# Seven GpSimd operations on 512 columns, each written as two on 256, in a four-layer graph kernel

## The edit

Five parts of GpSimd that hold seven operations on 512 columns for each sample (`finish_full` and `hid_low` run twice) are written with a loop over the two tiles of 256 columns. The parts keep their places in the timetable, and the semaphores that other engines wait for are raised by the last operation of each pair. In `out` the two multiplications now come first, then the two additions, and each addition waits for the multiplication of its own tile. VectorE's, ScalarE's and TensorE's instructions stay as they were.

```diff
--- before.py
+++ after.py
@@ -395,8 +395,9 @@
             def finish_full(half, s, n, before):
                 both = slice(2 * half, 2 * half + 2)
                 pool.wait_ge(full_elu, nth(n, 2, 1 + half))
-                pool.tensor_tensor(hid_t[s][:, both, :], hid_t[s][:, both, :], probs[s][:, 2 + half, :, :], ALU.add)\
-                    .then_inc(full_sum, 1)
+                for f in (2 * half, 2 * half + 1):
+                    add = pool.tensor_tensor(hid_t[s][:, f, :], hid_t[s][:, f, :], probs[s][:, 2 + half, f % 2, :], ALU.add)
+                add.then_inc(full_sum, 1)
 
             def finish(t, s, n, before):
                 pool.wait_ge(elu_ready[2], nth(n, 2, 1 + t))
@@ -405,9 +406,10 @@
 
             def hid_low_(i, s, n, before):
                 pool.wait_ge(hid_high_ready[i], nth(n, 2, 1))
-                half = slice(0, HT // 2)
-                pool.tensor_tensor(hid_low[s][:, half, :], hid_t[s][:, half, :], hid_high[s][:, half, :].bitcast(F32),
-                                   ALU.subtract).then_inc(hid_low_first[i], 1)
+                for f in range(HT // 2):
+                    low = pool.tensor_tensor(hid_low[s][:, f, :], hid_t[s][:, f, :], hid_high[s][:, f, :].bitcast(F32),
+                                             ALU.subtract)
+                low.then_inc(hid_low_first[i], 1)
 
             def down_low_(_, s, n, before):
                 pool.wait_ge(low_t_ready, nth(n, 4, 2))
@@ -418,17 +420,18 @@
                 pool.wait_ge(normed[3], nth(n, 2, 2))
                 if n == 1:
                     pool.wait_ge(*all_of("heads"))
-                pool.tensor_tensor(x_of(n)[:, :, :], x_of(n)[:, :, :],
-                                   beta_b[:, :].unsqueeze(1).to_broadcast([P, T, F]), ALU.add)
+                for t in range(T):
+                    pool.tensor_tensor(x_of(n)[:, t, :], x_of(n)[:, t, :], beta_b[:, :], ALU.add)
 
             def out(_, s, n, before):
                 pool.wait_ge(normed[4], nth(n, 2, 2))
-                pool.tensor_tensor(y_out[s][:, :, :], y_out[s][:, :, :],
-                                   gamma_b[:, :].unsqueeze(1).to_broadcast([P, T, F]), ALU.mult)\
-                    .then_inc(scaled_ready, 1)
-                pool.wait_ge(scaled_ready, n)
-                pool.tensor_tensor(y_out[s][:, :, :], y_out[s][:, :, :], x_of(n)[:, :, :], ALU.add)\
-                    .then_inc(y_ready, 1)
+                for t in range(T):
+                    pool.tensor_tensor(y_out[s][:, t, :], y_out[s][:, t, :], gamma_b[:, :], ALU.mult)\
+                        .then_inc(scaled_ready, 1)
+                for t in range(T):
+                    pool.wait_ge(scaled_ready, nth(n, 2, 1 + t))
+                    add = pool.tensor_tensor(y_out[s][:, t, :], y_out[s][:, t, :], x_of(n)[:, t, :], ALU.add)
+                add.then_inc(y_ready, 1)
 
             run(POOL, {"rstd": rstd_, "hid_low": hid_low_, "finish": finish, "finish_full": finish_full,
                        "down_low": down_low_, "beta": beta_,
```

## The program it belongs to

```python
x = x + L0(relu(layernorm(x)), adj)     # attention over masked scores, relu
x = x + L1(relu(layernorm(x)), adj)     # below
x = x + L2(relu(layernorm(x)), adj)     # attention over masked scores, elu
x = x + L3(relu(layernorm(x)), adj)     # 4 heads, projection, then layernorm * gamma + beta

# layer 1, from its input h (H = 512 between the two linear layers)
out = relu(h @ mlp1_w + mlp1_b)
out = elu(gat(relu(out), None, W_fc, a_fc)) + out
out = relu(out @ mlp2_w + mlp2_b)
out = relu(elu(gat(relu(out), adj, W_hand, a_hand)) + out)

# the end of layer 3
out = (out - mu) / sqrt(var + eps) * gamma + beta
x = x + out
```

## The kernel as it stood

| | before |
|---|---|
| time, median of 3 | 2795.7 us (2795.61 to 2798.65) |
| the profiled execution, time and span | 2794.54 us and 2792.6 us |
| PE busy | 2703.8 us, 97% |
| DVE busy | 2348.9 us, 84% |
| ACT busy | 2335.0 us, 84% |
| POOL busy | 1046.8 us, 37%, 1298 instructions |
| chain that ended last | PE 94%, DVE 3%, ACT 1%, POOL 1%, issue 1% |

### Its profile

How to read it: one execution, slowest core, us unless ns; L and a number is a source line. 1 busy time by engine, 2 the same in 40 slices (tenths; PEclk the granted TensorE clock), 3 DMA queues, 4 the chain that set the end, 5 groups by cost and what they waited for, 6 DMA issues and landing times.

```text
span 2792.6 us, 58709 instructions
## 1 busy us (share of the span) xinstructions
PE 2703.8 (97%) x20992; PEld 2479.6 (89%) x20992; DVE 2348.9 (84%) x8054; ACT 2335.0 (84%) x6156; POOL 1046.8 (37%) x1298
## 2 busy tenths in 40 slices
PE   4899999999999999999999999999999999999986
PEld 3799999999999999999999999999999999999974
DVE  5688888888888888888888888888888888888874
ACT  3688888888888888888888888888888888888873
POOL 2333433433433333333333343343343343343332
PEclk8999999999999999999999999999999999999998
DMA  3000000000000000000000000000000000000000
GB/s 117 1 9 9 16 17 9 16 17 9 16 17 9 16 17 9 16 17 9 16 16 9 17 16 9 16 16 9 17 16 9 16 16 9 16 17 9 5 9 12
DMA packets 24594, 43.34 MB, mean 16 GB/s; under 512 B 3696, under 2 KB 6512, under 8 KB 24304
## 3 DMA queue, kind: packets, MB, share of 16 engines
q1 hardware_dynamic: 24304, 39.60, 4.3%
HBM read 22.81 MB, written 16.78 MB: 14 GB/s over the span
## 4 chain that ended last, share of the span: by engine, by line
PE 94%; DVE 3%; ACT 1%; POOL 1%; issue 1%; DMA 0%; POOLq 0%; SPq 0%; DVEq 0%
PE banks L830 18%; PE banks L824 18%; PE banks L825 17%; PE banks L817 16%; PE banks L842 13%; PE banks L1059 4%; PE banks L1040 4%; PE banks L905 2%; PE banks L1070 1%; PE banks L925 1%; DVE probs L692 0%; DVE probs_t L591 0%; DVE stat L677 0%; DMA probs_t<-in_L_gnn_a_dram 0%; POOL rstd L393 0%
## 5 line engine op out<-in xcount | busy, mean ns | idle before, releaser
L842 PE MATMUL banks<-ident,probs 128*128 128x128 f32 x3072 | 452.0, 277 | 43.0 <-DVE probs L692 31.2
L842 PEld LDWEIGHTS banks<-ident,probs 128*128 128x128 f32 x3072 | 352.1, 141 | 75.9 <-DVE probs L692 29.9
L391 POOL TENSOR_TENSOR var_eps<-mean_var,eps 128x2 f32<-128x2 f32 x256 | 60.7, 237 | 880.8 <-DVE mean_var L680 880.8
L817 PE MATMUL banks<-h_buf,probs_t 128*128 128x256 f32 x1536 | 377.2, 382 | 2.1 <-ACT probs_t L502 2.1
L409 POOL TENSOR_TENSOR hid_low<-hid_t,hid_high 128x512 fp32r<-128x512 f32 x128 | 165.3, 1292 | 455.0 <-ACT hid_high L472 455.0
L817 PEld LDWEIGHTS banks<-h_buf,probs_t 128*128 128x128 f32 x1536 | 273.6, 191 | 30.7 <-ACT probs_t L502 2.9
L824 PE MATMUL banks<-w_full_high,hid_high 128*128 128x258 f32 (+1 forms) x1024 | 268.9, 295 | 9.1 <-DVE w_full_low L598 8.9
L496 ACT ACTIVATE probs<-probs,shift 128x256 f32<-128x256 f32 x512 | 256.8, 510 | 8.4 <-DVE probs L727 0.2
L551 ACT ACTIVATE probs<-probs,top 128x256 f32<-128x256 f32 x512 | 254.3, 501 | 4.6 <-DVE top L777 4.6
L825 PE MATMUL banks<-w_full_low,hid_high 128*128 128x258 f32 (+1 forms) x1024 | 257.5, 283 | 0.0
L727 DVE SCALAR_TENSOR_TENSOR probs<-probs 128x256 f32<-128x256 f32 x512 | 197.9, 419 | 25.7 <-ACT probs L490 20.5
(11 more groups left out here) (170 smaller groups left out, 9386.0 us busy)
## 6 DMA issues: line engine op xcount, KB each, us to landing
out_dram<-y_out SPq DMA_DIRECT2D x64, 256.0 KB, 2.1
x_even<-in_x_dram SPq DMA_DIRECT2D x32, 256.0 KB, 2.8
x_odd<-in_x_dram SPq DMA_DIRECT2D x32, 256.0 KB, 2.9
probs_t<-in_L_gnn_mlp_w_dram SPq DMA_DIRECT2D x2, 512.0 KB, 7.6
probs<-in_L_gnn_W_fc_dram SPq DMA_DIRECT2D x1, 1024.0 KB, 8.9
y_out<-in_L_gnn_W_dram SPq DMA_DIRECT2D x2, 256.0 KB, 5.6
probs_t<-in_L_gnn_a_dram SPq DMA_DIRECT2D x2, 256.0 KB, 6.7
hid_t<-in_L_gnn_a_fc_dram SPq DMA_DIRECT2D x1, 512.0 KB, 9.3
```

Source lines behind the costliest of these rows:

```text
L817: mm = pe.matmul(out, a, b, start=(k == 0), stop=(k == len(lhs) - 1))
L842: tr = pe.transpose(bank[:, b * 2 * P + a * P:b * 2 * P + (a + 1) * P], src[:, a, b * P:(b + 1) * P], ident[:, :])
```

## A guess before measuring

TensorE was taken to bound the kernel, with GpSimd's late root setting the end at one place per period. 64 periods at 0.3 us are 19 us: 2795.7 + 19 = 2815 us, between 2799 and 2834.

## Timing with the edit

The kernel now needs 1.3% more time.

| | before | after |
|---|---|---|
| time, median | 2795.65 us | 2831.59 us |
| ratio after to before, 95% interval | | 1.0126 [1.0108, 1.0143] |
| the profiled execution, time and span | 2794.54 and 2792.6 us | 2830.76 and 2828.7 us |
| PE busy | 2703.8 us | 2711.4 us |
| DVE busy | 2348.9 us | 2384.3 us |

A forecast was written before the change was run, and what follows sets the result against it.

The forecast's parts named there:

- The place: GpSimd's root for VectorE's normalised tile, which TensorE awaits: begun at 1412.15 us, not 1411.91, behind the burst in its queue.
- The price of the burst: Four operations ahead of the root, written as pairs: end about 0.55 us later, less some 0.1 us, so 0.45 us.
- the removed wait: In out, additions no longer wait for the multiplication just before them: some 0.1 us off the burst.
- the discount: TensorE's other short waits shrink and hide some of the 0.45 us delay, so about 0.3 us of each period stays.
- The other pairs have room: Outside the burst: beta and the earlier hid_low and finish_full have room; no loss was counted for them.
- The way to no loss: Out's addition, 1619 ns, waits on its predecessor's result; pairs give back about 0.3 us, time stays 2797 us; within 0.2%: 0.13.

## Looking back

### Why the direction was right and the size too small

The main cause: the four operations ahead of the reciprocal root in GpSimd's queue took 0.54 us longer in each period of one sample when they became eight, and GpSimd had to end them before two things that TensorE needs. One is the root itself, which began 0.60 us later and which VectorE needs for the normalised tile. The other is VectorE's hid_low, the remainder that TensorE multiplies: it can't run beside GpSimd's operations, got in only after the multiplications, and ended 0.48 us later. TensorE waits for it, and the variance that the root needs is made right behind it. TensorE is busy nearly all the time and can't catch up, so 0.57 us of each of the 63 periods between the starts of the 64 samples, 35.9 us in all, stayed in the time.

The runs place the loss in this burst. With only its first two operations written as pairs the kernel took 23.0 us more than before, with only the multiplication and addition of out 15.9 us, and with only the three operations outside the burst 0.9 us, which is nothing within the noise. With the changed kernel's multiplications and additions of out moved behind the root, all seven pairs still in it, the kernel took 2786.6 us, 45 us less than the 2831.6 us of the changed kernel and 10 us less than the kernel before.

A line that ties all runs together is the distance of two roots in GpSimd's timeline: that of layer 2, ahead of the burst, and that of layer 1, behind it. Each row is one period of one trace, near 1400 us.

| kernel | root to root, us | period, us | period less root to root |
|---|---|---|---|
| before | 10.16 | 41.75 | 31.59 |
| after | 10.76 | 42.34 | 31.58 |
| only the two pairs ahead of out | 10.43 | 42.16 | 31.73 |
| only the pairs of out | 10.43 | 42.09 | 31.66 |
| only the three pairs outside the burst | 10.21 | 41.80 | 31.59 |
| after, hid_low's operand in PSUM | 10.35 | 41.94 | 31.59 |
| before, hid_low's operand in PSUM | 9.84 | 41.42 | 31.58 |
| after, out moved | 9.94 | 41.60 | 31.66 |

What the root loses, the period loses within 0.02 us, but for three rows. Two stand above 31.59 by 0.14 and 0.07 us without a move of out; in these the tile behind the root took 1.27 and 1.21 us, against 1.13 to 1.17 us in the others in which TensorE waits for the tile, since GpSimd's down_low began with it. In the kernel before with hid_low's operand in PSUM the tile took only 0.73 us and its row is no lower, as TensorE no longer waited for the tile. With out moved the row is 0.07 us higher too, and the moved additions still took 1.79 us at their new place; where these 0.07 us arise is not shown. The table says between which two roots the loss lies; it doesn't tell hid_low from the queue, since both lie between them.

Point by point:

- The place was read rightly. GpSimd is busy 37% of the span, yet TensorE's one recurring wait for a named result went back to its root, which began 0.24 us after the variance was there, behind the burst. Of these some 0.08 us are no queue: with out moved, when GpSimd lay idle, the root still began 0.08 us after the variance. With only the three pairs outside the burst the time was 1.0003 [0.9994, 1.0012] of before, so three of seven pairs cost nothing that can be measured.
- The price of the burst was nearly right. The prediction had 0.55 us for four pairs less 0.1 us for the removed wait, 0.45 us. Measured from start to start it is 0.54 us: the first two pairs cost 0.14 and 0.13 us, the wait did give back some 0.12 us on the third, which cost 0.02, and the fourth cost 0.25, as its additions lost 0.12 us more to hid_low than before.
- The step that failed is the discount: that other short waits of TensorE would shrink, so that only 0.3 us of a period stays. None did. Its weight load has four short idle times in each period whose cause the profile doesn't name; three are as long in the trace after as before (0.4, 0.3 and 0.2 us), and the fourth, ahead of the matmuls with hid_low, grew from 0.2 to 0.7 us. 0.3 us should have been 0.57.
- A path was overlooked. The prediction had no term for VectorE's hid_low. It took 0.85 us before and 1.23 after, and TensorE's wait of 0.49 us for it is the larger of the two that the trace after shows. It was on TensorE's path in the kernel before already: TensorE's matmuls began 0.15 us after its end in both kernels, and the weight load's idle time of 0.2 us ahead of them was gone when hid_low ran unblocked in the kernel before. It also holds up the root: the variance came 0.47 us later after than before, so of the root's 0.60 us not all is GpSimd's queue. Both delays come from the same burst and are within about 0.1 us of each other (the root 0.60 us late, hid_low 0.48), so the two don't add.
- "The other pairs have room" holds within the measurement, but not quite in the trace: the burst began 0.06 us later, since ScalarE's high part waits for the first finish_full, and with only the three pairs outside the burst the root to root distance grew by 0.05 us.
- The way to no loss, that the 1619 ns of the addition came from waiting for the multiplication, was wrong. They came from VectorE's hid_low, which got in ahead of it. In runs that left out the true low part and took that operation's second operand from PSUM, the addition of the kernel before took 1.29 us, and in the changed kernel the pair took 1.43 us and not 1.88. The first ran in 2777.3 us, 19 us less than the kernel before; the second in 2808.7 us, 10.7 us more than the kernel before.

How much of the loss is queue and how much is blocking: with the blocking taken from both kernels the change still cost 1.0033 less 0.9931, about 1.0% or 29 us, against 36 us with it. So most of the loss is the longer operations themselves. The 7 us between the two, which would be that the engines hinder each other longer (the additions lose 0.45 us in place of 0.33), are no larger than their uncertainty, about 7 us from the intervals of the ratios; the periods in the table (0.52 us longer without the blocking, 0.59 with it) give 4 us. Nor was a run made in which only one of TensorE's two waits was on time and the blocking stayed; which would be the shorter of the two alone is not shown. And the pairs are not free with out moved: that kernel took 9 us more than the kernel before with hid_low's operand in PSUM, though in both hid_low took 0.69 us and the root followed the variance by 0.08 us. The two differ in more than the pairs, and no run splits these 9 us.

### What to carry to other kernels

An engine that is busy a third of the time can still set the end, at the one place where a short, urgent operation stands behind long ones in its order; ask there what the burst ahead costs from start to start. Where TensorE is full, don't discount a delay of its input because "other waits will shrink": look whether those waits depend on the delayed thing at all. Look also at what the other engines run beside the burst: an operation that a neighbour holds up can be on the same path. And a move in the order, at no cost in instructions, gave back more than the whole change took (45 us against 36); how much the same move would give the kernel before was not run.

### What the runs showed of the hardware

VectorE's operation with two operands in on-chip memory and GpSimd's operations kept each other out: hid_low took 0.85 to 1.23 us beside them and 0.69 with one operand in PSUM, and GpSimd's addition 1.62 us on 512 columns against 1.29. The page "SBUF — State Buffer" of the Trainium skill, section "Who interferes with whom", has this as a rule: VectorE with two inputs there contends with a GpSimd operation that reads there, the one issued first holds the port and the other is blocked. The traces agree, with one thing to see: VectorE came in between two back-to-back operations of GpSimd. Its record ended 0.54 us after that of the multiplications in both kernels. That is 0.15 us less than it takes alone, so the ends of the records and of the blocking agree no better than that. In the changed kernel VectorE's record began at 1429.18 us, just after the second multiplication had begun at 1429.13, so it waited for that one too, and the cut into two gave it no earlier chance here. VectorE's normalised tile met the same in a smaller way: its two operations took 0.73 us where both had begun before GpSimd's down_low, and 1.13 to 1.27 us where down_low began ahead of the second.
